# Second-layer bias sum behind the h operations, and one wait for all h of a chunk

**Profile.** The page is one execution under the profiler, slowest core; times in us unless marked ns, Lnnn a source line. Parts: engine busy times, 40 slices in busy tenths (PEclk is TensorE's granted clock), DMA queues, the critical chain, the costliest instruction groups (busy, mean ns, idle before and its releaser), DMA issues.

```text
span 1222.0 us, 27760 instructions
## 1 busy us (share of the span) xinstructions
PE 1152.4 (94%) x8062; PEld 1113.5 (91%) x8062; DVE 931.6 (76%) x2390; ACT 567.7 (46%) x1174; POOL 460.5 (38%) x937
## 2 busy tenths in 40 slices
PE   7789999999999999999999998499999999999998
PEld 6679989999989999899899998499999999999998
DVE  4758878878778787788788754568788888878885
ACT  2333434433434333334343432476666656667652
POOL 3313434433333434333344333334344344424432
PEclk9689989999999999999999999699999999999999
DMA  5000000000000000000000000412130303113000
GB/s 153 1 1 1 2 1 0 0 1 0 0 1 0 1 1 1 1 1 0 1 0 0 1 1 1 151 27 85 35 97 26 93 21 101 56 59 101 26 21 29
DMA packets 38843, 33.59 MB, mean 27 GB/s; under 512 B 12195, under 2 KB 34419, under 8 KB 38771
## 3 DMA queue, kind: packets, MB, share of 16 engines
q1 hardware_dynamic: 38771, 32.86, 8.7%
HBM read 23.83 MB, written 9.02 MB: 27 GB/s over the span
## 4 chain that ended last, share of the span: by engine, by line
PE 59%; DVE 20%; issue 10%; ACT 5%; DVEq 2%; POOL 1%; DMA 1%; SPq 1%; ACTq 0%; POOLq 0%
PE ps L1192 22%; PE ps L1263 18%; PE ps L1406 11%; PE ps L1132 5%; DVE xn L800 3%; DVE yb L1030 2%; PE ps L1197 2%; ACT gel L693 2%; ACT PT_hi L618 1%; DVE h_lo L1006 1%; DVE PT_lo L926 1%; DVE zs L885 1%; DVE st L888 1%; POOL x2s L521 1%; DVE yb L1025 1%
## 5 line engine op out<-in xcount | busy, mean ns | idle before, releaser
L1263 PE MATMUL ps<-V_hi,PT_hi 128*128 (+5 forms) x648 | 189.1, 292 | 0.0
L1263 PE MATMUL ps<-V_lo,PT_hi 128*128 (+5 forms) x648 | 186.8, 288 | 0.0
L1263 PE MATMUL ps<-V_hi,PT_lo 128*128 (+5 forms) x648 | 186.6, 288 | 0.0
L591 ACT ACTIVATE probs<-ps,smax 128x1101 f32<-128x1101 f32 (+1 forms) x72 | 85.0, 1181 | 212.9 <-DVE smax L860 212.9
L1406 PE MATMUL ps<-w_hi,h_hi 128*128 (+3 forms) x576 | 169.1, 294 | 8.3 <-DVE h_lo L1006 8.3
L693 ACT ACTIVATE gel<-ps,b_cur 128x384 f32<-128x384 f32 (+1 forms) x192 | 106.5, 555 | 124.4 <-PE ps L1192 76.3
L1406 PE MATMUL ps<-w_lo,h_hi 128*128 (+3 forms) x576 | 162.0, 281 | 0.0
L1406 PE MATMUL ps<-w_hi,h_lo 128*128 (+3 forms) x576 | 161.9, 281 | 0.0
L1192 PE MATMUL ps<-xT_hi,G_hi 128*128 (+3 forms) x432 | 149.8, 347 | 1.3 <-DVE G_lo L845 1.3
L1192 PE MATMUL ps<-xT_lo,G_hi 128*128 (+3 forms) x432 | 143.5, 332 | 0.0
L1192 PE MATMUL ps<-xT_hi,G_lo 128*128 (+3 forms) x432 | 143.4, 332 | 0.0
(11 more groups left out here) (179 smaller groups left out, 2876.8 us busy)
## 6 DMA issues: line engine op xcount, KB each, us to landing
w_raw<-in_L_ffn_W SPq DMA_DIRECT2D x32, 512.0 KB, 5.7
out<-yb SPq DMA_DIRECT2D x64, 128.0 KB, 1.7
b_raw<-in_L_ffn_b SPq DMA_DIRECT2D x16, 128.0 KB, 5.9
img<-in_x SPq DMA_DIRECT2D x2, 784.0 KB, 5.4
posb<-in_L_tok_pos SPq DMA_DIRECT2D x1, 1024.0 KB, 8.8
Z<-in_txt SPq DMA_DIRECT2D x1, 616.0 KB
out<-yb SPq DMA_DIRECT2D x8, 77.0 KB
wq_sb<-in_L_attn_Wq SPq DMA_DIRECT2D x1, 256.0 KB, 6.2
```

Of the source, the lines that this page charges most:

```text
L591: act.activation(probs[0:r, 0:S].rearrange("p (a b) -> p a b", b=SW), scores[0:r], ACT.Exp, bias=smax[0:r, j, 2:3], scale=SCALE, accum_out ...
L1263: m = pe.matmul(ps[0:r, OB, 0:D], PT[0:kr, kt, 0:r], v_at(V, b, kt, kr), start=(n == 0), stop=(n == 3 * NT - 1))
```

**Old kernel.**

- median of 3: 1221.49 us (1220.01 to 1224.14)
- profiled execution: 1223.77 us, span 1222.0 us
- granted TensorE clock, mean: 0.965
- TensorE busy: 1152.4 us (94%)
- VectorE busy: 931.6 us (76%)
- ScalarE busy: 567.7 us (46%)
- GpSimd busy: 460.5 us (38%)

**Task.**

```python
h = gelu(einsum('nd,edf->enf', xf, W1) + b1[:, None, :], approximate=False)   # F = 512
y = einsum('enf,efd->end', h, W2) + b2[:, None, :]
w_dense = zeros((N, E)).at[arange(N)[:, None], top_i].add(top_w)              # two experts each
out = einsum('ne,end->nd', w_dense, y).reshape(B, S, D)
out = layer_norm(out + x, gamma, beta)
```

**Patch.** On VectorE the wait for `x2b_ready` and the two operations of `sum_b2` for the next batch element go from ahead of chunk 1's eight `low_h` operations to behind them, ahead of the copy of the first-layer bias and of the first output tile's operations. On TensorE, `second_layer` waited ahead of each h tile of its first output tile (j = 0) for that tile's low part, and in chunk 0 for each expert's second-layer weights ahead of that expert's h tiles; now it waits once, ahead of the first matmul, for all eight low parts and in chunk 0 for both experts' weights. The other two output tiles have no such waits, before or after.

```diff
                 if c == 0 and has_next:
                     take_w(b + 1)
-                if c == 1 and has_next:
-                    wait_apart(dve, x2b_ready, NT * (b + 1))
-                    sum_b2(b + 1)
                 for f in range(4, NF):
                     low_h(b, c, f)
                 if more:
                     for f in range(4):
                         low_h(*nxt(b, c), f)
+                if c == 1 and has_next:
+                    wait_apart(dve, x2b_ready, NT * (b + 1))
+                    sum_b2(b + 1)
                 if c and has_next:
                     take_b1(b + 1, c - 1)
                 ln3(b, c, 0)
@@
                 r = nrows(c, j)
                 pe.wait_ge(y_done, t + TC + (1 if j == 2 else 0))
                 i = 0
+                if j == 0:
+                    pe.wait_ge(h_lod, 4 + n + NF)
+                    if c == 0:
+                        pe.wait_ge(w2_lod, TOPK * (b + 1))
                 for f in range(NF):
                     k, q = f // FQ, f % FQ
-                    if j == 0:
-                        pe.wait_ge(h_lod, 4 + n + f + 1)
-                        if c == 0 and q == 0:
-                            pe.wait_ge(w2_lod, TOPK * b + k + 1)
                     for H, W in ((h_hi, w2_hi), (h_hi, w2_lo), (h_lo, w2_hi)):
```

**Outcome.** New time over old: 1.0216, so slower.

| | before | after |
|---|---|---|
| median | 1222.45 us (4 executions) | 1249.13 us (1246.54 to 1250.05) |
| ratio to before | | 1.0216, 95% interval 1.0192 to 1.0241 |
| profiled span | 1222.0 us | 1248.0 us |
| granted TensorE clock, mean | 0.965 | 0.964 |
| TensorE busy | 1152.4 us | 1158.3 us |

The account below looks back on a forecast made before the run. TensorE was taken as busy almost throughout the expert stage's 54.1 us per batch element. 7 times +0.8 is +5.6 us, plus +3.5 us in the last, together +9 us on 1221.5: 1230.0 us, between 1223.0 and 1237.0.

Parts of the forecast that it names:

- chunk 0: Expert stage, chunk 0: TensorE, ready at 1069.78, must stand until about 1072.0 for the h tiles, 2.2 us.
- the moved sum: Chunk 1: h operations start 2.3 us earlier and 0.83 us of VectorE idle per batch element goes.
- nearly cancel: Chunk 1: TensorE arrives near 1089.3, h 7 ends near 1089.9, against work that before ended 1.9 us late.
- VectorE's time for h 4 to 7 in chunk 1: Chunk 1: VectorE, free at 1086.63, ends h 7 near 1089.9.
- chunk 2: Chunk 2: TensorE starts at 1107.5 instead of 1106.22, +1.3 us; some 0.8 us pass into the next batch element.
- The last batch element: No bias sum to move; new wait paid in chunks 0 and 2, less what its slack takes: estimated +3.5 us.

**Why the prediction was wrong.**

The prediction was 1230.0 us (1223 to 1237) on 1221.5: slower, by 0.8 us in each of seven batch elements and 3.5 us in the last. The direction held, and so did the single wait's holes as the source of the loss; the size was short by two thirds, and 1249.1 us lies outside the range. Batch elements follow each other in the expert stage, each in three chunks (0, 1, 2); the times of a chunk below run from the start of its h tiles to that of the next chunk's.

**Main cause.** The single wait makes TensorE start a chunk's first output tile only when the eighth h tile is split, that is, when VectorE has written its low part. VectorE splits that one 1.9 us after TensorE is free in chunk 0 and 1.6 us after it in chunk 1. Before, TensorE spent that time on the first h tiles (12 matmuls on four of them, about 1.4 us). With the single wait alone the kernel took 1251.8 us, with the moved bias sum alone 1215.1 us, with both 1249.1 us, and the kernel before 1220.1 to 1222.5 us. In a batch element at the full clock the single wait costs 3.7 us (56.71 us against 53.04 with the moved sum alone), and the moved sum gives 1.0 us back.

**Right: chunk 0.** A hole of 2.2 us was expected; the chunk takes 19.94 us instead of 17.77, +2.17 us. TensorE's idle time in it is 1.9 us.

**Right: the moved sum is itself a gain.** It removes VectorE's wait for GpSimd and lets the h operations go first: with it alone a batch element takes 53.04 us instead of 54.1, ratio 0.9944 (0.9916 to 0.9973).

**Wrong: chunk 1 does not give back what chunk 0 loses.** The prediction had the two "nearly cancel": TensorE, arriving 2.2 us late, would find h 7 missing by some 0.6 us only, and would win the 1.9 us that chunk 1 lost before. Measured, chunk 1 gained only 0.07 us: it takes 19.06 us instead of 19.13, with a hole of 1.59 us of its own, so the two chunks together are 2.1 us longer. Two steps failed:

- By the prediction's own figures the two do not cancel. A start at 1089.9 instead of 1087.0 is 2.9 us late, less 1.9 leaves 1.0 us, and no term stood for it.
- The mis-sized term is VectorE's time for h 4 to 7 in chunk 1. The prediction let them end 3.3 us after VectorE was free; they took 4.1 us, 1.03 us each, because GpSimd was still at its six additions of the chunk before. For chunk 2 the prediction did take the slower rate, 3.8 us for four. GpSimd's rows around chunk 1's h operations, in the kernel after and then in the kernel before:

```profile
1042.10 2.50 POOL L521 TENSOR_TENSOR x2s<-x2s,b_sum 128x256 f32<-128x256 f32 x3
1044.58 3.06 POOL L513 TENSOR_TENSOR Z<-Z,beta_row 128x256 f32 x3
```

```profile
1084.73 2.51 POOL L521 TENSOR_TENSOR x2s<-x2s,b_sum 128x256 f32<-128x256 f32 x3
1087.21 2.34 POOL L513 TENSOR_TENSOR Z<-Z,beta_row 128x256 f32 x3
```

In the kernel after, GpSimd works from 1042.10 to 1047.64 and VectorE's h operations of chunk 1 start at 1043.93. Before, they started at 1088.89 and GpSimd ended at 1089.55, so the overlap fell mostly on the two sum operations, and TensorE worked on h 0 to 3 during part of it. In chunk 0, with GpSimd idle, five h operations take 2.43 us.

That VectorE is late mostly by its overlap with GpSimd was shown by cutting GpSimd's second set of additions to 2 of 256 columns. Five h operations then take 2.93 us in chunk 1, and a scaling operation of VectorE ahead of chunk 0's h operations takes 2.8 us instead of 4.2. The holes of the full batch elements are gone, and a batch element takes 52.60 us, against 52.12 us for the kernel before with the same cut: the change costs 0.5 us instead of 2.6. The two full kernels are 26.7 us apart by medians, the two with the cut 10.4 us. So the price of the wait depends on how late VectorE is.

With the single wait kept in chunk 0 only, chunk 1 takes 17.20 us and a batch element 54.27 us. Chunk 1 takes 18.12 us with the moved sum alone, so 0.9 of chunk 0's 2.2 us are given back there, and only while chunk 1 waits tile by tile.

**Wrong: chunk 2 absorbs nothing.** The prediction let chunk 2's first output tile start 1.3 us later in its batch element than before, and 0.8 us of that pass on. It started 2.6 us later (949.50, 47.41 us after the batch element's first h tile, where it was 943.88, 44.82 us after it), and 2.67 us passed on (56.71 us instead of 54.04). VectorE's h operations of chunk 2, in the kernel after and before:

```profile
945.51 4.87 DVE L1006 TENSOR_TENSOR h_lo<-gel,h_hi 128x333 fp32r<-128x333 f32 x6
```

```profile
942.05 5.95 DVE L1006 TENSOR_TENSOR h_lo<-gel,h_hi 128x333 fp32r<-128x333 f32 x8
```

The prediction let them start 0.7 us earlier, by the moved sum; they started 0.4 us later (43.42 us after the first h tile instead of 42.99). In chunk 1 VectorE now stood 0.65 and 0.32 us for TensorE's late output tiles, and its gain was gone. Chunk 2 has a hole of 0.33 us of its own and takes 17.71 us instead of 17.14. By chunks, 2.17 - 0.07 + 0.57 = 2.67 us, where 0.8 was expected.

**Missed: the clock.** No term stood for it. After four of the six holes of 1.9 us in chunk 0 the granted clock was 0.50 for over 3 us, and the batch element took 58.22 instead of 56.71 us: 4 times 1.51 = 6.0 us of the 26.0. With 17 transposes in place of that hole, everything else as in the changed kernel, six of six periods were 56.7 us and none lost the clock in chunk 0. What ties the two together more firmly is all eight traces from 800 us to the last output tile: TensorE fell to the half clock ten times there, each time right behind a hole of 1.85 to 2.3 us, out of 29 such holes, and never elsewhere. A hole of 1.44 us, as the kernel before has, was never followed by it, nor one of 1.6 us in the changed kernel; holes of 1.9 to 2.3 us were, but not each time (in 2 of 13 with the single wait alone, in 2 of 6 with it in chunk 0 only). The Trainium skill, page "TensorE: Matmul & The Clock Gate", section "Part 1: The HAM clock gate", says that this clock passes a gate with two states, half and full, set by how busy the engine has recently been; the traces agree in that a stretch of 3.1 us within such a fall has 0.50 and an undisturbed batch element 1.00.

**The last batch element** came out near, +3.8 us measured and +3.5 predicted, in part by luck: chunk 0 cost less than expected (1.7 us, not 2.2) and the last chunk more (2.0 us, not 1.3).

What stays open: why the same hole costs the clock in one batch element and not in the next. And why, ahead of chunk 0's h operations, one VectorE operation takes 4.17 us each time while GpSimd does its six additions, where in chunks 1 and 2 both engines get on, at about 1 us per operation.

**What to carry to other kernels.**

One wait in place of eight staggered ones saved nothing here, even with GpSimd's work cut and no hole left in the full batch elements (52.60 us against 52.12), and it gives up the work that could start on early tiles. Price it as (last tile ready) minus (engine arrives), per occurrence, with the rate at which the tiles are made under contention at that moment, not the rate elsewhere in the trace. The cost came out some 0.3 us above the idle time of a hole (2.17 us for one of 1.9). Before booking that one stage gives back what another lost, ask whether the same new wait stands in that stage too, and carry every remainder on. A hole of about 2 us in front of TensorE may be followed by a stretch at half clock, so add a term for it: here 1.5 us each in four of six such holes, fewer in the other kernels.

**What the runs showed of the hardware.**

VectorE's difference of two tiles in SBUF (128x384) took 0.49 us with GpSimd idle and 1.03 us beside GpSimd's additions, which themselves took 1.02 us each there (three in 3.06 us) instead of 0.77 (three in 2.32 us). The equal times fit an alternation of the two engines, operation by operation.

```profile
1019.26 4.18 DVE L1030 SCALAR_TENSOR_TENSOR yb<-yb,rs,Z 128x256 f32<-128x256 f32 x1 [0.35 <-DVE yb L1025]
```

```profile
1019.61 2.14 POOL L521 TENSOR_TENSOR x2s<-x2s,b_sum 128x256 f32<-128x256 f32 x3
1021.71 2.32 POOL L513 TENSOR_TENSOR Z<-Z,beta_row 128x256 f32 x3
```

These two fences, timelines of VectorE and of GpSimd in the kernel after, show the other form: an operation that takes 0.48 us elsewhere takes 4.18 us and ends 0.6 us before GpSimd's last addition does. With the second set of additions cut to 2 columns it took 2.78 us. The Trainium skill, page "SBUF — State Buffer", section "Who interferes with whom", says that a VectorE instruction with two SBUF inputs contends with a GpSimd instruction that reads SBUF, through a port pair held as an exclusive lock. The alternation and the one long stall both fit a lock; which of the two forms comes when, no run here shows.
